# Eight-way interleaved feature order and ten gathers per span in a fused text and token encoder

### What does this kernel compute?

```python
h_tok = s4d_kernel(log_dt, x, B, inv_A_real, A_imag, 1024)      # 8 x 128 x 1024
chars = codebook[x_txt]                                         # 8 x 512 x 1024, 64 characters
m1 = roll(chars, 1, time) (first row 0);  m2 = roll(chars, 2, time) (first two rows 0)
tri = chars * roll(m1, 1, features) * roll(m2, 2, features)
hdc = 0.7 * tri + 0.3 * chars
M[t, s] = 0.95 ** (t - s) for t >= s, rows divided by their sum
h = concatenate([h_tok, M @ hdc], axis=1)                       # 8 x 640 x 1024
h = h + layernorm(h) @ (weight * block_mask).T                  # first layer
h = h + layernorm(h) @ (dequant(packed, scales) + ortho).T      # second layer
```

### What does the change do?

Feature d now lies on partition d div 8, block d mod 8. The shifts by one and two features then turn block e into its neighbours e-1 and e-2, so a span needs ten gathers, for blocks -2 to 7, of 258 columns each; shifts in time become shifts of the columns read. ScalarE keeps copies of the gathered blocks in three rotating buffers, and VectorE multiplies with a neighbour still in PSUM. The gathers -2 and -1 of the next span are issued inside the second layer of the odd tile before. ScalarE and VectorE take the fourth slot's products ahead of the normalising of the rows and of z_low. The first layer's weights are turned from strided columns, the rows are read from h_rows in the interleaved order, and the doubling of the token heads builds the low three bits of time in Y and the others in U.

```diff
@@ gather, on TensorE
-            def gather(q, d, par):
-
-                n = KT * q + d
-                if d == 0:
-                    pe.wait_ge(hot_ready, q + 1)
-                after(pe, prod_ready, n)
-                pe.matmul(psG[:, 0, 0:CW], cb[:, 1 + d * P:1 + (d + 1) * P], hot[par][:, 1:CW + 1],
-                          start=True, stop=True)
-                pe.matmul(psG[:, 0, CW:2 * CW], cb[:, d * P:(d + 1) * P], hot[par][:, 0:CW],
-                          start=True, stop=True).then_inc(c12_done, 1)
-                after(pe, enc_ready, n)
-                pe.matmul(psG[:, 1, 0:CW], cb[:, 2 + d * P:2 + (d + 1) * P], hot[par][:, 2:CW + 2],
-                          start=True, stop=True).then_inc(c0_done, 1)
+            def gather(q, e, par):
+
+                if e == -2:
+                    pe.wait_ge(hot_ready, q + 1)
+                if e < 0:
+                    after(pe, enc_ready, KT * q)
+                else:
+                    pe.wait_ge(chars_ready, KT * q + min(e + 1, KT))
+                if e > 0:
+                    pe.wait_ge(prod_ready, KT * q + e)
+                if e > 1:
+                    pe.wait_ge(enc_ready, KT * q + e - 1)
+                features = cb[:, 2 + e:2 + e + KT * (P - 1) + 1:KT]
+                pe.matmul(psG[:, e % 2, 0:CW + 2], features, hot[par][:, 0:CW + 2],
+                          start=True, stop=True).then_inc(gathered, 1)
@@ columns of the first weight matrix, on TensorE
+            def columns_of(l, rows, k):
+
+                return rows[:, k:KT * (P - 1) + k + 1:KT] if l == 0 else rows[:, k * P:(k + 1) * P]
@@ slots of a tile, on TensorE
                 def slot(s):
                     if kind == "text":
-                        gather(q + 1, 4 * (j % 2) + s, (j // 2 + 1) % 2)
+                        par = (j // 2 + 1) % 2
+                        if s == 0 and j % 2 == 0:
+                            if first:
+                                gather(q + 1, -2, par)
+                                gather(q + 1, -1, par)
+                        else:
+                            gather(q + 1, 4 * (j % 2) + s, par)
+
+                def late_slot(k):
+                    if k == 2 and kind == "text" and j % 2 == 0:
+                        gather(q + 1, 0, (j // 2 + 1) % 2)
+
+                def next_slot(k):
+                    n = next_span(g, j)
+                    if k == 6 and n is not None:
+                        gather(n, -2, j // 2)
+                        gather(n, -1, j // 2)
...
-                    layer1(q, i, j, 0)
+                    layer1(q, i, j, 0, late_slot)
...
-                    layer2(i - 1, 1, (z_hi, z_lo))
+                    layer2(i - 1, 1, (z_hi, z_lo), next_slot)
+                elif w2_turns:
+                    next_slot(6)
@@ ScalarE
-            def gathered(n):
-
-                act.wait_ge(c12_done, n + 1)
-                after(act, prod_ready, n)
-                act.activation(c1s[:, :], psG[:, 0, 0:CW], ACT.Identity, scale=cs[:, 8:9]).then_inc(c1_ready, 1)
+            def keep_chars(q, e):
+
+                act.wait_ge(gathered, GATHERS * q + e + 3)
+                if e > 0:
+                    act.wait_ge(prod_ready, KT * q + e)
+                else:
+                    after(act, prod_ready, KT * q)
+                act.activation(chars[:, (e + 2) % 3, :], psG[:, e % 2, 0:CW], ACT.Copy).then_inc(chars_ready, 1)
...
-                act.activation(hrow[j].rearrange("p (a b) -> p a b", a=KT), h_rows[0][:, :, j % 2, :], ACT.Identity,
+                act.activation(hrow[j].rearrange("p (b a) -> p b a", a=KT),
+                               h_rows[0][:, :, j % 2, :].rearrange("p a b -> p b a"), ACT.Identity,
...
+                if ahead:
+                    slot_in(3)
                 if not tile00:
                     normalised()
                 if not tile01:
-                    slot_in(3)
+                    if not ahead:
+                        slot_in(3)
                     slot_out(3)
+                if next_span(g, j) is not None:
+                    for e in (-2, -1):
+                        keep_chars(next_span(g, j), e)
@@ VectorE
-                dve.wait_ge(c1_ready, n + 1)
-                dve.tensor_tensor(prod[:, :], c1s[:, :], psG[:, 0, CW:2 * CW], ALU.mult).then_inc(prod_ready, 1)
+                dve.wait_ge(chars_ready, KT * q + min(d + 1, KT - 1) + 1)
+                after(dve, enc_ready, n)
+                dve.scalar_tensor_tensor(out=prod[:, :], in0=psG[:, (d - 1) % 2, 1:CW + 1], scalar=cs[:, 8:9],
+                                         in1=chars[:, d % 3, :], op0=ALU.mult, op1=ALU.mult)\
+                    .then_inc(prod_ready, 1)
                 between(0)
                 dve.wait_ge(prod_ready, n + 1)
-                dve.wait_ge(c0_done, n + 1)
-                dve.scalar_tensor_tensor(out=prod[:, :], in0=prod[:, :], scalar=cs[:, 9:10], in1=psG[:, 1, 0:CW],
-                                         op0=ALU.add, op1=ALU.mult).then_inc(enc_ready, 1)
+                if d < KT - 2:
+                    dve.wait_ge(chars_ready, KT * q + d + 3)
+                else:
+                    dve.wait_ge(gathered, GATHERS * q + d + 3)
+                dve.scalar_tensor_tensor(out=prod[:, :], in0=prod[:, :], scalar=cs[:, 9:10],
+                                         in1=psG[:, d % 2, 2:CW + 2], op0=ALU.add, op1=ALU.mult)\
+                    .then_inc(enc_ready, 1)
...
-                rows = hrow[j].rearrange("p (a b) -> p a b", a=KT)
-                dve.scalar_tensor_tensor(out=rows, in0=h_rows[1][:, :, j % 2, :], scalar=rowscale[:, col:col + 1],
+                rows = hrow[j].rearrange("p (b a) -> p b a", a=KT)
+                low_rows = h_rows[1][:, :, j % 2, :].rearrange("p a b -> p b a")
+                dve.scalar_tensor_tensor(out=rows, in0=low_rows, scalar=rowscale[:, col:col + 1],
...
+                if ahead:
+                    slot_in(3)
                 if not first or j >= 1:
                     finish(i - 1, (j + 3) % 4, 0)
                 z_low(i)
                 if not tile01:
-                    slot_in(3)
+                    if not ahead:
+                        slot_in(3)
@@ GpSimd
-                for l in range(LA):
-                    w = 2 ** l
+                for l in range(LY, LOGS):
+                    w = 2 ** (l - LY)
                     double(U, U[:, :, :, 0:w], U[:, :, :, w:2 * w], Ut[:, :, :, 0:w], l, w, False)
                 y4 = Y[:, :, :, :, :].rearrange("p h r b c -> p h r (b c)")
-                for l in range(LA, LOGS):
-                    w = CH * 2 ** (l - LA)
+                for l in range(LY):
+                    w = CH * 2 ** l
```

More of the change, by code:

```diff
@@ L60, in fusion_kernel @@
     CONSTS = 12
-    LA = 7
+    LY = 3
+    GATHERS = KT + 2
     assert D == 1024 and V == 64 and 2 * V == P and N == 64 and H == P
@@ L92, in fusion_kernel @@
         ones = sb("ones", [P, P], F32)
-        blocks = sb("blocks", [P, P], F32)
         decay = sb("decay", [P, CW], F32)
+        chars = sb("chars", [P, 3, CW], F32)
         cb = sb("cb", [P, D + 2], F16)
@@ L99, in fusion_kernel @@
         hot = [sb(f"hot{n}", [P, CW + 2], F16) for n in range(2)]
-        c1s = sb("c1s", [P, CW], F32)
         prod = sb("prod", [P, CW], F32)
@@ L131, in fusion_kernel @@
         zp = sb("zp", [P, 2, LOGS, H2], F32)
+        blocks = zp[:, 0, 0:2, :].rearrange("p a b -> p (a b)")
         psT = ps("psT", [P, 2, HD], F32)
@@ L191, in fusion_kernel @@
         w_lo = [sem("w1_lo_ready"), sem("w2_lo_ready")]
-        hot_ready, c12_done, c0_done = sem("hot_ready"), sem("c12_done"), sem("c0_done")
-        c1_ready, prod_ready, enc_ready, scanned = (
-            sem(n) for n in ("c1_ready", "prod_ready", "enc_ready", "scanned"))
+        hot_ready, gathered, chars_ready = sem("hot_ready"), sem("gathered"), sem("chars_ready")
+        prod_ready, enc_ready, scanned = (sem(n) for n in ("prod_ready", "enc_ready", "scanned"))
         hi_ready, lo_ready, tok_copied = sem("hi_ready"), sem("lo_ready"), sem("tok_copied")
@@ L234, in makes, with next_span @@
             return "text" if q < 2 * NB else "token" if q < 2 * NBT else None
+        def next_span(g, j):
+            if not isinstance(g, int):
+                return 2 * g + j // 2 + 2 if j % 2 == 1 else None
+            q = 2 * g + j // 2 + 2
+            return q if j % 2 == 1 and q < 2 * NB else None
         def group_of(g, j):
@@ L407, in product1, with layer1 @@
                     mm.then_inc(l1_done, 1)
-            def layer1(q, i, j, h):
+            def layer1(q, i, j, h, between=lambda k: None):
                 after(pe, h1_ready, 2 * (i - 1) + h + 1)
                 for k in range(KT):
+                    between(k)
                     if j % 2 == 0 and h == 0:
@@ L423, in product2, with layer2 @@
                     mm.then_inc(l2_done, 1)
-            def layer2(i, h, z_cols):
+            def layer2(i, h, z_cols, between=lambda k: None):
```

(32 more changed lines are left out.)

### Where does the old version spend its time?

The page is one execution under the profiler, slowest core; times in us unless marked ns, Lnnn a source line. Parts: engine busy times, 40 slices in busy tenths (PEclk is TensorE's granted clock), DMA queues, the critical chain, the costliest instruction groups (busy, mean ns, idle before and its releaser), DMA issues.

```text
span 1032.4 us, 14602 instructions
## 1 busy us (share of the span) xinstructions
PE 951.9 (92%) x4658; PEld 468.3 (45%) x4658; DVE 697.4 (68%) x1549; ACT 458.7 (44%) x780; POOL 367.9 (36%) x492
## 2 busy tenths in 40 slices
PE   3395789999989999998999899999998999999998
PEld 2152444444534544454445445444544444444443
DVE  6979978787777677668766767777877454344432
ACT  3784654444344434443444344444433455354321
POOL 3850099890740092039006600838482000000000
PEclk9997899999999999999999999999999999999999
DMA  9751122433314222222333242323232333422512
GB/s 269 256 149 21 27 61 61 87 65 90 82 41 86 61 66 61 66 61 66 76 92 69 58 85 62 67 62 67 62 62 62 62 74 94 78 62 62 107 56 61
DMA packets 184553, 81.46 MB, mean 79 GB/s; under 512 B 171840, under 2 KB 175040, under 8 KB 184512
## 3 DMA queue, kind: packets, MB, share of 16 engines
q1 hardware_dynamic: 184512, 80.94, 33.5%
HBM read 18.00 MB, written 20.97 MB: 38 GB/s over the span
## 4 chain that ended last, share of the span: by engine, by line
PE 60%; DVE 20%; issue 10%; ACT 8%; DMA 1%; SPq 1%; DVEq 0%; ACTq 0%
PE psA L403 10%; PE psA L404 10%; PE psA L405 10%; PE psB L419 8%; PE psB L421 8%; PE psB L420 8%; DVE s L828 3%; PE psT L438 3%; DVE hrow L974 2%; DVE prod L820 2%; DVE prod L816 2%; ACT z L611 2%; ACT z L688 2%; ACT z_parts L692 1%; DVE w_lo L798 1%
## 5 line engine op out<-in xcount | busy, mean ns | idle before, releaser
L403 PE MATMUL psA<-w_hi,s_hi 128*128 128x512 f16 x640 | 246.4, 385 | 1.9 <-DVE w_lo L798 1.8
L404 PE MATMUL psA<-w_lo,s_hi 128*128 128x512 f16 x640 | 246.3, 385 | 0.0
L405 PE MATMUL psA<-w_hi,s_lo 128*128 128x512 f16 x640 | 245.7, 384 | 0.0
L419 PE MATMUL psB<-w_hi,z_hi 128*128 128x512 f16 x624 | 237.0, 380 | 2.4 <-DVE w_lo L798 2.4
L420 PE MATMUL psB<-w_lo,z_hi 128*128 128x512 f16 x624 | 237.0, 380 | 0.0
L421 PE MATMUL psB<-w_hi,z_lo 128*128 128x512 f16 x624 | 237.0, 380 | 0.0
L611 ACT ACTIVATE z<-hrow,row_mean 128x1024 f32<-128x1024 f32 x80 | 91.9, 1148 | 172.4 <-DVE row_mean L955 105.2
L581 ACT ACTIVATE s_hi<-s 128x256 f16<-128x256 f32 x160 | 66.5, 416 | 224.1 <-DVE s L828 222.6
L1299 POOL TENSOR_TENSOR zg<-zp,ones 128x80 f32<-128x80 f32 x16 | 5.8, 364 | 299.8 <-PE psT L438 299.8
L962 DVE SCALAR_TENSOR_TENSOR hrow<-psB,ws,hrow 128x512 f32<-128x512 f32 x80 | 59.7, 746 | 71.0 <-PE psB L421 70.9
L835 DVE TENSOR_TENSOR s_lo<-s,s_hi 128x256 f16<-128x256 f32 x160 | 85.7, 539 | 29.4 <-ACT s_hi L581 29.4
(11 more groups left out here) (209 smaller groups left out, 1322.2 us busy)
## 6 DMA issues: line engine op xcount, KB each, us to landing
out<-hrow SPq DMA_DIRECT2D x39, 512.0 KB, 3.2
tok<-in_L_attn_weight SPq DMA_DIRECT2D x8, 512.0 KB, 6.5
tok<-in_L_ffn_w_ortho SPq DMA_DIRECT2D x6, 512.0 KB, 4.2
w_hi<-in_L_ffn_base_packed SPq DMA_DIRECT2D x1, 2048.0 KB, 10.3
s<-in_L_attn_mask SPq DMA_DIRECT2D x3, 512.0 KB, 6.8
z_parts<-in_L_attn_mask SPq DMA_DIRECT2D x3, 512.0 KB, 6.4
idx<-in_x_txt SPq DMA_DIRECT2D x8, 129.0 KB, 3.3
idx<-in_x_txt SPq DMA_DIRECT2D x8, 128.0 KB, 3.6
```

The costliest lines, as they stand in the source:

```text
L403: pe.matmul(psA[:, h, :], hi, wh, start=(k == 0), stop=False)
L404: pe.matmul(psA[:, h, :], hi, wl, start=False, stop=False)
L405: mm = pe.matmul(psA[:, h, :], lo, wh, start=False, stop=(k == KT - 1))
L419: pe.matmul(psB[:, h, :], z_cols[0][:, k, :], wh, start=(k == 0), stop=False)
```

### How long did it take before?

| | |
|---|---|
| median of 3 runs | 1035.77 us |
| profiled execution, its own time | 1034.13 us |
| its span | 1032.4 us |
| TensorE busy | 951.9 us (92%) |
| VectorE busy | 697.4 us (68%) |
| ScalarE busy | 458.7 us (44%) |
| GpSimd busy | 367.9 us (36%) |
| mean granted clock of TensorE | 0.978 |

### What was predicted before the run?

The prediction took TensorE to bound the kernel from about 165 us to the end of the text batches. It summed 1035.8 - 21.6 (gathers) - 12 (waits) = 1002 us, range 990 to 1016.

### Did it help?

New time over old: 0.9766, so faster.

The changed kernel takes 1011.89 us (median of 4 runs, 1010.01 to 1012.59) where the kernel before took 1036.45 us beside it: a ratio of 0.9766, 95% interval 0.9741 to 0.9792. The forecast was 1002 us with a range of 990 to 1016. So the time is in the range, but over a quarter of the forecast gain is missing (24.6 us against 34).

The account below looks back on a forecast made before the run.

Parts of the forecast that it names:

- TensorE sets the pace: From about 165 us to the end of the text batches, TensorE was taken as the limit, busy 389.7 of 400 us.
- 196 gathers fewer shorten its stream by 21.6 us: Fourteen spans in the saturated stretch, each with 10 gathers instead of 24, at 0.11 us per gather: 21.6 us off TensorE.
- Of 15.7 us of waits, 12 go by moving the fourth block's products: Between 165 and 850 us, TensorE's 7 waits for VectorE's first product total 15.7 us; 12 us were counted as going.
- The added waits are covered: ScalarE's fourth-block copy delays z by some 0.6 us; transposes were to fit in 12 us before low z's use.
- If both row passes double and half of it is exposed, the time is 1052 us: Strided h_rows reads add 1.49 + 1.14 us on some 38 tiles, 100 us, half exposed; slower was given 0.03.
- VectorE's first product goes from 412 to about 481 ns, hidden: In each tile, VectorE's first product was to lengthen by 4 x 0.07 us, hidden, so nothing was counted.
- the 4 us that the forecast gave setup: Setup, with its strided weight turns, was allowed to give or take 4 us around the forecast time.

### Why the forecast held in the sum and missed in its parts

The measured outcome is 24.6 us less (1036.45 to 1011.89 us, ratio 0.9766, interval 0.9741 to 0.9792). The main cause is the order of the work. With the fourth block's products moved ahead of the row work and nothing else changed, the kernel before fell from 1034.76 to 1008.01 us; with everything changed but this move, it took 1066.21 us, 31 us more than before. The rest of the change, put on top of the move, brought nothing: the ten gathers take off 19.9 us where nothing waits (1008.01 to 988.1), but they came with two costs that gave it all back. These are the reading of the rows with a stride (999.36 us with it, 988.1 with unit stride, whose output has its features permuted at the same amount of work: 11.3 us) and ScalarE's token copies behind the kept blocks (1011.89 us, 999.36 in the other order: 12.5 us).

These four steps are a chain from one kernel to the next, so that -26.8 - 19.9 + 11.3 + 12.5 = -22.9 us is the difference of its ends and no check of its parts; the 24.6 differ from it by the kernel before, which moved between 1034.76 and 1037.03 us from one comparison to the next. In another order the parts have other sizes: taken out of the changed kernel, the move is worth 54.3 us. Seen from TensorE alone, the changed kernel lost the old waits and took new ones of much the same length (15.7 us became 18.9), so that what is left to see there is mostly the fewer gathers.

1. TensorE sets the pace, and 196 gathers fewer shorten its stream by 21.6 us: right. 19.9 us were measured between two kernels with next to no waits.

2. Of 15.7 us of waits, 12 go by moving the fourth block's products: the mechanism was right, the term was too small, and in the changed kernel it was covered by something else. The move alone brought 26.8 us and left TensorE busy for 684.78 of 685 us. What the sum left out is the clock behind a wait. The window tables of the kernel before show two stretches of 3.4 us that each follow a wait of 2.5 us; below them are matmuls of the first one:

```profile
393.67:397.07 3.40, 3.40 (x10) 1.32 (x11) 2.76 (x6) 0.78 (x2) 0.51 (x1) 0.53 0.71 137
489.60:493.00 3.40, 3.20 (x16) 1.51 (x17) 2.72 (x7) 0.78 (x2) 0.58 (x1) 1.00 0.68 132
...
393.67 0.40 PE L390 MATMUL psG<-hot,cb 128*128 128x256 f16 x1 [2.54 <-DVE prod L816]
...
394.37 0.63 PE L403 MATMUL psA<-w_hi,s_hi 128*128 128x512 f16 x1
394.80 0.63 PE L404 MATMUL psA<-w_lo,s_hi 128*128 128x512 f16 x1
...
396.90 0.38 PE L403 MATMUL psA<-w_hi,s_hi 128*128 128x512 f16 x1
397.12 0.38 PE L404 MATMUL psA<-w_lo,s_hi 128*128 128x512 f16 x1
```

In the first the granted clock is 0.53, close to the lower of TensorE's two levels (1.2 GHz), and the matmuls of 512 columns start 0.43 us apart; in the second it is 1.00 (2.4 GHz), and they start 0.215 us apart. Three gathers and six such matmuls take 3.23 us in the first (393.67 to 396.90); 0.11 us for a gather and 0.215 us for a matmul would make 1.6. Five of the six long waits of the kernel before (2.50 to 2.67 us) have such a stretch behind them (clock 0.52 to 0.64), and by the starts of their matmuls these five cost 1.5 to 2.0 us each, together 9 us beside the waits themselves. All gaps in the starts of the kernel before from 165 to 805 us, beyond 0.11 us behind a gather and 0.215 us behind the others, add up to 28 us, enough for the whole 26.8; with the move alone they add up to 0.5 us, and in the changed kernel to 24. The changed kernel has two of the stretches at the lower clock after 165 us, and the kernel with the move alone has none in the text batches.

3. The added waits are covered, and so stand in the sum as nothing: this is the step that failed. I checked whether z would be ready for the next tile's second layer, which it was. I didn't check the third slot's product, which stands on VectorE behind the whole row chain and is needed between the halves of the second layer. There the changed kernel waits 18.9 us in ten waits. Two things pushed it there, and each was shown by taking it away. ScalarE had to keep the next span's first blocks, gathered late in the second layer, before it copied the token group; with the copies first, 18.9 us of waits became 7.0. And the row chain had grown by the stride; with that gone as well, 1.0 us was left. In time the two are the 12.5 and 11.3 us from above.

4. If both row passes double and half of it is exposed, the time is 1052 us: named as the way to lose, and priced as unlikely. The passes did nearly double on ScalarE (1138 to 2072 ns) and grew by half on VectorE (1485 to 2207 ns). Put alone into the kernel before, the strided reads cost 19.7 us (1034.76 to 1054.42), and in the changed kernel 11 us. The passes grew by 1.66 us per tile in all, 63 us over 38 tiles instead of the 100 us of a doubling; most of that was hidden under TensorE. The Trainium skill, "Advanced Engine Details and Errata", section "SBUF Cachelines", says that accesses which each fall in another 16-byte line pay a penalty. The rows are read here with 512 bytes between neighbours (256 elements of f16), and the passes show the penalty: about 0.9 and 0.7 us per 1024 elements.

5. VectorE's first product goes from 412 to about 481 ns, hidden: 475 ns, and hidden in the loop. In setup, where VectorE is the busiest engine (88.9 of 102.1 us), it isn't: the stretch from the fifth mask reduction to the third span's one-hot matrix grew by 2.8 us, of which the strided reads are 1.5 (104.90 to 103.35 us with unit reads and the token copies first) and the rest in part from the longer first products (twelve of them in this stretch, 411 to 467 ns, 0.7 us in all). The 2.8 us lie within the 4 us that the forecast gave setup.

So the sum came out near because two errors had opposite signs: the gain from the moved products was undersized by more than half (12 us for 26.8), and the new waits, with the 23.8 us that the two steps above measured, were left out. That the two errors left no more than some 9 us between them is luck.

What is open: in the kernel before, in the tile behind a token group, GpSimd works at the same time, and VectorE's pass for z's low part takes 2.77 instead of 1.23 us (at 486.52 us, with a GpSimd operation that reads SBUF from 485.86 to 488.20). The Trainium skill, "SBUF — State Buffer", section "Who interferes with whom", says that a VectorE instruction with two SBUF inputs contends with a GpSimd instruction that reads SBUF. The trace agrees with that. It would explain why the long waits of the kernel before come once per batch, but no run here took GpSimd's work away, so its share isn't measured. With the move alone the pass still takes 2.67 us in such tiles, and TensorE waits for nothing behind it: the moved product no longer stands behind the pass.

### What carries over to other kernels?

Where one engine sets the pace, list for every hand-over in its program which instruction of the other engines it needs and what stands ahead of that one in program order; a change that adds a hand-over or lengthens a pass is priced there, and not by the share of busy time. Moving a product ahead of slow work cost nothing and was worth more (26.8 us) than 196 gathers less (19.9 us). A new layout is paid for at every place that reads the old one: time those passes first.

### What did the runs show of the hardware?

- An f16 operand of 1024 elements, read with 512 bytes between neighbours, took 2072 ns instead of 1138 on ScalarE and 2207 instead of 1485 on VectorE, with an f32 result written in order in both cases.
- A stationary operand read with a stride costs as well, but little: the gathers' weight loads take 143 ns (16 bytes between neighbours) where they took 98, and the f32 loads of the turned first weights 196 to 198 ns on average where they took 162. Where the matmuls before the gathers start 0.215 us apart, the first of these is hidden: with the waits taken away, all gaps in TensorE's starts from 165 to 805 us add up to 2 us.
- A wait of 2.5 to 2.7 us on TensorE cost 1.5 to 2.0 us more in 5 of 6 cases of the kernel before, where a stretch near half clock (0.52 to 0.64) followed. The wait that ended at 489.68 us had none behind it (1.00).
- The setup's loads moved the start of the work: VectorE's second mask reduction waited 1.01 us for its DMA in one profile and 4.00 us in another, and the fifth starts between 30.43 and 33.41 us in the profiles of the eight kernels, so the span of a single profile can be 3 us off for that alone.
